# Regrouping token features through DRAM: smaller stores in the consumer's order, fewer and longer loads, and another place in SyncE's queue

## The chip, the cores and the metric

The kernel runs on one core of a Trainium2 chip. The metric is the device time of one execution in microseconds, as the median of several runs.

## The reference

```python
x = x + _layernorm(attn(_layernorm(x), Wq, Wk, Wv, Wo))    # x: (4, 1024, 512)
x = x + _layernorm(ffn(_layernorm(x), gate_cp, up_cp, down_cp))
...
# attn: q = x Wq, k = x Wk, v = x Wv; softmax over the 512 features of (qT k) / 4; times vT; times Wo
# ffn: gate_w, up_w (2048 x 512) and down_w (512 x 2048) are Catmull-Rom splines of 1D control points
w = 0.5 * (2.0 * p1 + (p2 - p0) * f + (2.0 * p0 - 5.0 * p1 + 4.0 * p2 - p3) * f2 + (3.0 * p1 - p0 - 3.0 * p2 + p3) * f3)
inter = silu(hidden @ gate_w.T) * (hidden @ up_w.T)
return inter @ down_w.T
```

## The kernel before

The program has two blocks. `attention_block` works batch by batch (4 batches of 1024 tokens) and writes x1, the result of the first residual, to DRAM. `ffn_block` works on 8 groups of 512 tokens, each of 4 quarters of 128.

The feed-forward part never builds its gate and up weights. A piece of 128 neighbouring inputs of one spline row is a few cubic pieces, so it multiplies the normalised tokens with a small table of features (powers and a window, 8 each for every one of 16 tiles and 4 pieces k of the hidden size), and the result z with unit weights. `TokenFeatures` makes z for one quarter: `stats` and `norm` (VectorE), `high` (ScalarE) and `low` (VectorE) give a split fp16 pair, `turn` transposes it on TensorE, `turn_copy` copies it, `products` multiplies it with the feature table, and `z_high` (line 1031) and `z_low` (line 1062) write `z_hi` and `z_lo`. In these two a partition is one tile t and one feature f (16 x 8 = 128), and the free dimensions are k and token.

The matmuls of `gate_up` (line 1542) want it the other way: a partition for every f, k and kind, the tiles side by side in the free dimension (`z0`, `z1`, used in turn). The data goes through a DRAM tensor, `token_features`. `spill` (lines 989 to 1002) stores one half, 64 partitions, which is 8 of the 16 tiles, in three DMAs of 256 KB: the high features, the window, the low features. Rows there are 4 KB long. `load_z` (lines 1136 to 1147) waits until the three have landed and reads the half back in four DMAs of 32 partitions and 256 KB each (the high features twice), in runs of 1 KB. One group is 1.5 MB out and 2 MB back.

All DMAs are issued by SyncE, in one queue, in the order of the program. In `ffn_block` every engine runs the same `schedule` (line 1236): groups 0 and 1 written out, groups 2 to 5 as a loop over pairs (TensorE alone has them written out, `loop=False`), groups 6 and 7 written out. A group has 16 steps i, in four quads j; in step i TensorE computes the gate and up products of tile i + 2 (from i = 14 on, those of the next group's tiles 0 and 1), moments of the tiles before, and one of 16 `part`s of the group before, a quarter of the down product of one quarter of the tokens. ScalarE applies silu (line 1373) and casts (line 1369), VectorE multiplies (`product`, line 1442), GpSimd makes low parts (line 1328).

SyncE's part of a quad is at lines 1290 to 1300. It loads tokens for features two groups ahead, then, for each quarter q of the group before whose output is due (`EVAC_AT`: q = 0 at i = 6, 1 at 10, 2 at 14, 3 at 2 of the next group), `finish` waits for VectorE's `o_finish` (line 1473) and stores it (line 1271), and `reload` waits until that store has landed and loads x1 of quarter q + 2 into the same slot of `x_res` (line 1267). There are two slots, so `o_finish` of quarter 2 (at i = 14) uses what `reload` of quarter 0 (at i = 6) has loaded:

```python
dve.wait_ge(res2_loaded[q], held(dve, g * 16 + 16))
dve.wait_ge(o_mr, n)
dve.wait_ge(o_normed, n)
```

At the end of quad 1, `regroup` (line 1281) spills both halves of the next group's z and loads both; its first z matmul stands at i = 14, that of the second half at i = 6 of the next group. Group 0 is spilled and half loaded at the end of `attention_block`, among its stores of x1 (lines 286 to 308).

Of the kernel before, what the change touches and what calls it, by code (L numbers as in the profile page):

```python
# [34 lines left out]
P = 128  # L35
# [28 lines left out]
def attention_block(nc, x, wq, wk, wvT, wo, x1, raw_ctrl, unit_ctrl, unit_coef, job_in, s_dram, d_dram,  # L64
# [20 lines left out]
    with ExitStack() as ctx:  # L85
# [116 lines left out]
        last_banks = [chain[:, 3, :], chain[:, 2, :]]  # L202
        assert XR == 4 and NT == 2 * K
# [4 lines left out]
        def _(sp):  # L208
# [40 lines left out]
            def body(b, more):  # L249
# [41 lines left out]
                for t in range(NT):  # L291
# [12 lines left out]
                    if not more and t == 0:  # L304
                        feats.spill(sp, 1, 0)
# [629 lines left out]
class TokenFeatures:  # L935
# [4 lines left out]
    def __init__(self, ctx, nc, K, tiles, spilled):  # L940
# [8 lines left out]
        self.SPILLS = 3  # L949
# [39 lines left out]
    def spill(self, sp, half, g, buf=0):  # L989

        K, high, low = self.K, self.z_parts[buf][0], self.z_parts[buf][1]
        rows = slice(half * P // 2, (half + 1) * P // 2)
        if half == 0:
            sp.wait_ge(self.z_hi_done, (g + 1) * self.Q * 2)
        sp.dma_start(self.spilled[1, rows], high[rows, 0:K, :]).then_inc(self.z_spilled[half], 16)
        sp.dma_start(self.spilled[2, rows], high[rows, K:2 * K, :]).then_inc(self.z_spilled[half], 16)
        if half == 0:  # L1000
            sp.wait_ge(self.z_ready, (g + 1) * self.Q)
        sp.dma_start(self.spilled[0, rows], low[rows, 0:K, :]).then_inc(self.z_spilled[half], 16)
# [89 lines left out]
class FfnInputs:  # L1092
# [43 lines left out]
    def load_z(self, sp, feats, g, par, half):  # L1136

        z = self.z0 if par == 0 else self.z1  # L1140
        tiles = slice(half * self.half, (half + 1) * self.half)
        group = feats.K * POWERS
        sp.wait_ge(feats.z_spilled[half], (g + 1) * feats.SPILLS * 16)
        for at, part in enumerate((0, 1, 2, 1)):
            source = feats.spilled[part, half * P // 2:(half + 1) * P // 2]
            sp.dma_start(z[at * group:(at + 1) * group, tiles, :],  # L1146
                         source.rearrange("(t f) k n -> (f k) t n", f=POWERS)).then_inc(self.z_loaded[par][half], 16)


def ffn_block(nc, x1, feats, ffn_in, d_dram, moments, c_gate, c_up, c_out, out, id16):  # L1150
# [25 lines left out]
    with ExitStack() as ctx:  # L1176
# [59 lines left out]
        def schedule(engine, quad, loop=True):  # L1236
# [8 lines left out]
            if loop:  # L1245
                with engine.Fori(0, GROUPS // 2 - 2) as pair:
                    for par in range(2):
                        group(2 * pair + (2 + par), par, pair + 2, Q, Q, True)
            else:
                for g in range(2, GROUPS - 2):  # L1250
                    group(g, g % 2, g // 2 + 1, Q, Q, True)
# [13 lines left out]
        def _(sp):  # L1265
# [15 lines left out]
            def regroup(g, par, loads_before):  # L1281


                for half in range(2):
                    sp.wait_ge(z_loaded[1 - par][half], loads_before * 64)
                    feats.spill(sp, half, g, 1 - par)
                for half in range(2):
                    ffn_in.load_z(sp, feats, g, par, half)

            def quad(g, par, count, j, made, begun, more):  # L1290
# [4 lines left out]
                for i in range(4 * j, 4 * j + 4):  # L1295
                    for before, q in outputs(g, i, 2):
                        finish(before, q)
                        reload(before, q)
                if j == 1 and not (isinstance(g, int) and g == GROUPS - 1):
                    regroup(g + 1, 1 - par, count)  # L1300
# [228 lines left out]
        def _(pe):  # L1529

            def gate_up(n, i, par, count):


                if i % HALF == 0:
                    pe.wait_ge(z_loaded[par][i // HALF], count * 64)
# [89 lines left out]
            schedule(pe, quad, loop=False)  # L1625
# [185 lines left out]
def feature_tables(units, cols_of_x, K, n_ctrl, n_samples):  # L1811
# [60 lines left out]
    coef, near = coef.transpose(1, 0, 2, 3), near.transpose(1, 0, 2, 3)  # L1872
    coef = np.concatenate([coef.reshape(K * POWERS, 5, -1), near.reshape(K * WINDOW, 5, -1)])
    points = np.concatenate([np.tile(points, (n, 1, 1)) for n in (POWERS, WINDOW)])
# [3 lines left out]
def build(nc, x, wq, wk, wvT, wo, raw_ctrl, unit_ctrl, unit_coef, job_in, moments, features, out):  # L1878
# [9 lines left out]
    z_spill = nc.dram_tensor("token_features", (3, P, hidden // P, 512), F16, kind="Internal").ap()  # L1888
# [59 lines left out]
```

## Time and profile before

| | us |
|---|---|
| median of 3 runs | 761.9 |
| lowest, highest run | 761.78, 769.3 |
| the profiled execution | 769.3 |
| its span, first to last instruction | 767.5 |
| TensorE busy, of the span | 678.7 (88%) |
| VectorE busy, of the span | 534.8 (70%) |
| GpSimd busy, of the span | 440.3 (57%) |
| ScalarE busy, of the span | 373.1 (49%) |
| share of 16 DMA engines | 51.6% |

Times in views are microseconds from the first instruction. PE is a matmul of TensorE, PEld its weight load, DVE VectorE, ACT ScalarE, POOL GpSimd and SP SyncE; a q behind the name is the engine's sequencer, which issues DMAs. `out<-in` names what an instruction writes and reads. A row's duration of a DMA issue is the sequencer's time; the transfer lands later. Releasers of waits are inferred from semaphores.

### The profile page before, as it was taken

The numbers are of one execution on the slowest core, as the hardware profiler recorded it, in microseconds if no ns is written. First come the engines' busy times: TensorE is split into PE (matmuls) and PEld (weight loads), VectorE is DVE, ScalarE is ACT, GpSimd is POOL, SyncE is SP. The second block draws the span as 40 slices with busy tenths as digits, with TensorE's granted clock in tenths as the row PEclk, the third lists the DMA queues.
The fourth block names the chain that finished last, engine by engine and source line by source line (L and its number), as shares of the span: only waits on it lengthen the run. The fifth ranks groups of instructions, "written<-read, shape, count | busy, mean of one in ns | idle before, by whom it ended". The sixth has DMA issues, their size and how long they took to land. (4 is left out here: it accounts for less than half of the span.)

```text
span 767.5 us, 16316 instructions
## 1 busy us (share of the span) xinstructions
PE 678.7 (88%) x5872; PEld 477.2 (62%) x5872; DVE 534.8 (70%) x993; ACT 373.1 (49%) x635; POOL 440.3 (57%) x615
## 2 busy tenths in 40 slices
PE   5897899999999999999747698998988899897996
PEld 3675677878687877777623365555655556564565
DVE  7666763588547963674746688897979999774553
ACT  3532232333233333242336676675766777575641
POOL 5279848456772859801415566464655657465642
PEclk9899899999999999999958899999999999999998
DMA  6814557233651557402883909367393846538212
GB/s 221 308 56 154 189 175 258 86 118 129 211 190 41 178 173 259 125 2 42 234 244 116 214 29 210 94 180 165 118 192 119 191 130 181 132 98 194 70 70 97
DMA packets 65549, 114.98 MB, mean 150 GB/s; under 512 B 12624, under 2 KB 29136, under 8 KB 65488
## 3 DMA queue, kind: packets, MB, share of 16 engines
q1 hardware_dynamic: 65488, 114.16, 51.6%
q8 instruction: 39, 0.64, 0.3%
q14 instruction: 22, 0.18, 0.1%
HBM read 81.76 MB, written 32.37 MB: 149 GB/s over the span
## 5 line engine op out<-in xcount | busy, mean ns | idle before, releaser
L1328 POOL TENSOR_TENSOR act<-inter,act 128x512 f16<-128x512 f32 x128 | 158.6, 1247 | 100.3 <-ACT act L1369 100.3
L1442 DVE SCALAR_TENSOR_TENSOR inter<-ubank,c_up,gated 128x512 f32<-128x512 f32 x128 | 95.5, 746 | 60.6 <-ACT gated L1373 59.9
L1583 PE MATMUL ybank<-down,act 128*128 128x160 f16 x512 | 112.1, 238 | 0.0
L1584 PE MATMUL ybank<-down,act 128*128 128x160 f16 x512 | 111.4, 236 | 0.0
L1585 PE MATMUL ybank<-down,act 128*128 128x160 f16 x512 | 111.4, 236 | 0.0
L1373 ACT ACTIVATE gated<-gbank,c_gate 128x512 f32<-128x512 f32 x128 | 87.8, 686 | 36.0 <-PE gbank L1542 34.3
L1369 ACT CAST act<-inter 128x512 f16<-128x512 f32 x128 | 79.4, 620 | 52.9 <-DVE inter L1442 51.9
L1542 PE MATMUL gbank<-z,s_all 128*32 128x512 f16 x512 | 53.0, 404 | 26.8 <-DMA z<-token_features 15.8
L1583 PEld LDWEIGHTS ybank<-down,act 128*128 128x128 f16 x512 | 50.7, 99 | 36.6 <-issue 32.8
L1542 PE MATMUL ubank<-z,s_all 128*32 128x512 f16 x512 | 52.5, 400 | 11.4 <-DVE inter L1442 10.8
L1584 PEld LDWEIGHTS ybank<-down,act 128*128 128x128 f16 x512 | 50.9, 99 | 3.8
L633 DVE SCALAR_TENSOR_TENSOR tu_lo<-chain,tu_hi 128x512 fp32r<-128x512 f32 x32 | 22.1, 690 | 42.3 <-ACT tu_hi L501 42.2
L1585 PEld LDWEIGHTS ybank<-down,act 128*128 128x128 f16 x512 | 51.0, 100 | 0.0
L369 POOL TENSOR_TENSOR yr<-ymv,eps 128x1 f32<-128x1 f32 x32 | 19.9, 621 | 50.3 <-DVE ymv L717 50.2
L1542 PEld LDWEIGHTS gbank<-z,s_all 128*32 128x32 f16 x512 | 13.2, 93 | 55.2 <-issue 17.1
L501 ACT ACTIVATE tu_hi<-chain 128x512 fp32r<-128x512 f32 x32 | 19.1, 597 | 57.8 <-PE chain L792 57.6
L1473 DVE SCALAR_TENSOR_TENSOR x_res<-y,orr,x_res 128x512 f32<-128x512 f32 x32 | 39.6, 1236 | 8.0 <-ACT y L1391 8.0
L790 PE MATMUL chain<-z_hi 128*128 128x512 f16 (+3 forms) x128 | 37.9, 307 | 8.0 <-DVE z_lo L618 8.0
L1558 PE MATMUL mbank<-act,basis 128*32 128x512 f16 x512 | 42.4, 411 | 0.6 <-POOL act L1328 0.6
L1046 DVE TENSOR_SCALAR xn<-x_ln,hmv,hr 128x512 f32<-128x512 f32 x32 | 40.6, 1269 | 3.2 <-POOL hr L1015 3.2
L501 ACT ACTIVATE ga_hi<-chain 128x512 fp32r<-128x512 f32 (+3 forms) x32 | 16.4, 517 | 52.9 <-PE chain L792 52.9
L411 POOL TENSOR_TENSOR job<-job 128x640 f32<-128x640 f32 x24 | 38.2, 1592 | 1.2 <-DMA job<-job_in 1.2
(195 smaller groups left out, 1965.0 us busy)
## 6 DMA issues: line engine op xcount, KB each, us to landing
x_ln<-x SPq DMA_DIRECT2D x64, 256.0 KB, 3.6
z<-token_features SPq DMA_DIRECT2D x64, 256.0 KB, 6.0
job<-job_in SPq DMA_DIRECT2D x24, 640.0 KB, 4.5
shared<-x SPq DMA_DIRECT2D x32, 256.0 KB, 2.7
x<-shared SPq DMA_DIRECT2D x32, 256.0 KB, 2.0
token_features<-z_hi SPq DMA_DIRECT2D x32, 256.0 KB, 4.1
x_res<-x SPq DMA_DIRECT2D x32, 256.0 KB, 2.7
out<-x_res SPq DMA_DIRECT2D x32, 256.0 KB, 2.1
```

What stands on the lines that cost most here:

```text
L411: pool.tensor_tensor(job[:, k % 2, 0], job[:, k % 2, 0], job[:, k % 2, 1], ALU.mult).then_inc(job_mult, 1)
L1046: dve.tensor_scalar(self.xn[:, 0, :], self.x_ln[:, slot, :], self.hmv[:, 0:1], self.hr[:, 1:2], ALU.subtract, ALU.mult).then_inc(self.h_no ...
L1328: pool.tensor_tensor(hidden[par][:, i, TOK:2 * TOK], inter[:, i % INTERS, :], hidden[par][:, i, 0:TOK], ALU.subtract).then_inc(inter_ready, 1)
L1369: act.copy(hidden[par][:, i, 0:TOK], inter[:, i % INTERS, :]).then_inc(inter_hi_done, 1)
L1373: act.activation(gated[:, slot % 2, :], gbank[:], ACT.Silu, scale=c_gate[:]).then_inc(silu_done, 1)
L1442: dve.scalar_tensor_tensor(out=inter[:, i % INTERS, :], in0=ubank[:], scalar=c_up[:], in1=gated[:, i % 2, :], op0=ALU.mult, op1=ALU.mult). ...
L1473: dve.scalar_tensor_tensor(out=x_res[:, q % 2, :], in0=y[:, q % 2, :], scalar=orr[:, q, 2:3], in1=x_res[:, q % 2, :], op0=ALU.subtract, op ...
L1542: mm = pe.matmul(bank[rows], s_all[:, side, c, w, rows], z[par][:, i // 4 * 4 + u, :], start=True, stop=True)
L1558: mm = pe.matmul(bank[32 * col:32 * col + 32], basis[:, r, 32 * half:32 * half + 32], hidden[par][:, r, part * TOK:(part + 1) * TOK], star ...
L1583: pe.matmul(out, hidden[par][:, r, high], box[:, 0], start=False, stop=False)
L1584: pe.matmul(out, hidden[par][:, r, high], box[:, 1], start=False, stop=False)
L1585: mm = pe.matmul(out, hidden[par][:, r, low], box[:, 0], start=False, stop=False)
```

## The change

`token_features` gets the shape (3, K, 8, 16, 512): kind, k, feature, tile, token, which is the order in which z is read. A spill of a half is now 12 DMAs, one for each kind and k, of 64 partitions x 1 KB; on the DRAM side a row of 1 KB goes to each of 8 tiles and 8 features. `load_z` is two DMAs: 96 partitions (all three kinds) and 32 (the high features again), each in runs of 8 KB; semaphores count 32 instead of 64. In `regroup` the order is: spill of half 0 (12), first six spills of half 1, load of half 0, last six spills of half 1, load of half 1. `reload` of quarter 0 moves from ahead of `regroup` to behind it. At the end of attention the spill of half 1 is spread over tiles 0 and 1, six each. TensorE's groups 2 to 5 become a loop. The host's tables are reordered to fit the new order of rows (not shown).

```diff
                     if not more and t < 3:
                         sp.wait_ge(feats.h_normed, t + 1)
                         feats.load(sp, x1_t, XR + t, t)
-                    if not more and t == 0:
-                        feats.spill(sp, 1, 0)
+                    if not more and t < 2:
+                        feats.spill(sp, 1, 0, t * SPILLS // 2, (t + 1) * SPILLS // 2)
...
-        self.SPILLS = 3
+        self.SPILLS = 3 * K
...
-    def spill(self, sp, half, g, buf=0):
-        K, high, low = self.K, self.z_parts[buf][0], self.z_parts[buf][1]
+    def spill(self, sp, half, g, first=0, last=None, buf=0):
+        K, tiles = self.K, self.spilled.shape[3] // 2
+        high, low = self.z_parts[buf]
         rows = slice(half * P // 2, (half + 1) * P // 2)
-        if half == 0:
-            sp.wait_ge(self.z_hi_done, (g + 1) * self.Q * 2)
-        sp.dma_start(self.spilled[1, rows], high[rows, 0:K, :]).then_inc(self.z_spilled[half], 16)
-        sp.dma_start(self.spilled[2, rows], high[rows, K:2 * K, :]).then_inc(self.z_spilled[half], 16)
-        if half == 0:
-            sp.wait_ge(self.z_ready, (g + 1) * self.Q)
-        sp.dma_start(self.spilled[0, rows], low[rows, 0:K, :]).then_inc(self.z_spilled[half], 16)
+        for n in range(first, self.SPILLS if last is None else last):
+            if half == 0 and n == 0:
+                sp.wait_ge(self.z_hi_done, (g + 1) * self.Q * 2)
+            if half == 0 and n == 2 * K:
+                sp.wait_ge(self.z_ready, (g + 1) * self.Q)
+            part, k = (1, 2, 0)[n // K], n % K
+            source = (low[rows, k, :], high[rows, k, :], high[rows, K + k, :])[part]
+            dest = self.spilled[part, k][:, half * tiles:(half + 1) * tiles, :]
+            sp.dma_start(dest.rearrange("f t n -> t f n"), source).then_inc(self.z_spilled[half], 16)
...
     def load_z(self, sp, feats, g, par, half):
         z = self.z0 if par == 0 else self.z1
         tiles = slice(half * self.half, (half + 1) * self.half)
-        group = feats.K * POWERS
         sp.wait_ge(feats.z_spilled[half], (g + 1) * feats.SPILLS * 16)
-        for at, part in enumerate((0, 1, 2, 1)):
-            source = feats.spilled[part, half * P // 2:(half + 1) * P // 2]
-            sp.dma_start(z[at * group:(at + 1) * group, tiles, :],
-                         source.rearrange("(t f) k n -> (f k) t n", f=POWERS)).then_inc(self.z_loaded[par][half], 16)
+        rows = feats.K * (2 * POWERS + WINDOW)
+        sp.dma_start(z[0:rows, tiles, :], feats.spilled[:, :, :, tiles].rearrange("a k f t n -> (a k f) t n")
+                     ).then_inc(self.z_loaded[par][half], 16)
+        sp.dma_start(z[rows:P, tiles, :], feats.spilled[1, :, :, tiles].rearrange("k f t n -> (k f) t n")
+                     ).then_inc(self.z_loaded[par][half], 16)
...
                 for half in range(2):
-                    sp.wait_ge(z_loaded[1 - par][half], loads_before * 64)
-                    feats.spill(sp, half, g, 1 - par)
-                for half in range(2):
-                    ffn_in.load_z(sp, feats, g, par, half)
+                    sp.wait_ge(z_loaded[1 - par][half], loads_before * 32)
+                feats.spill(sp, 0, g, buf=1 - par)
+                feats.spill(sp, 1, g, 0, feats.SPILLS // 2, buf=1 - par)
+                ffn_in.load_z(sp, feats, g, par, 0)
+                feats.spill(sp, 1, g, feats.SPILLS // 2, buf=1 - par)
+                ffn_in.load_z(sp, feats, g, par, 1)
...
                 for i in range(4 * j, 4 * j + 4):
                     for before, q in outputs(g, i, 2):
                         finish(before, q)
+                        if j != 1:
+                            reload(before, q)
+                if j == 1:
+                    if not (isinstance(g, int) and g == GROUPS - 1):
+                        regroup(g + 1, 1 - par, count)
+                    for before, q in outputs(g, 6, 2):
                         reload(before, q)
-                if j == 1 and not (isinstance(g, int) and g == GROUPS - 1):
-                    regroup(g + 1, 1 - par, count)
...
-            schedule(pe, quad, loop=False)
+            schedule(pe, quad)
...
-    z_spill = nc.dram_tensor("token_features", (3, P, hidden // P, 512), F16, kind="Internal").ap()
+    z_spill = nc.dram_tensor("token_features", (3, hidden // P, POWERS, tiles, 512), F16, kind="Internal").ap()
```


## Rows read from the trace of the kernel before

**Rows 1.** The cores' spans and clocks.

```profile
core 0: 767.5 us, clock 0.955
```

**Rows 2.** Waits: engine, line, waited for: us in total, times, longest. TensorE's, then SyncE's.

```profile
PE gbank L1542 <- DMA z<-token_features: 15.8, 7, 4.1
...
SPq L338 <- DMA x<-shared: 5.3, 1, 5.3
```

**Rows 3.** Timeline of ScalarE at 551 us; chain of waits from 420 us.

```profile
551.19 0.60 ACT L1031 ACTIVATE z_hi<-turned 128x512 f16<-128x512 f32 x1
...
419.44 1.08 ACT z_hi L1031 x2
```

**Rows 4.** Timeline of SyncE, 547 to 578 us: start, us, line, transfer, count.

```profile
550.85 0.35 SPq L1271 DMA_DIRECT2D out<-x_res  x1
553.09 0.33 SPq L1267 DMA_DIRECT2D x_res<-x  x1
553.56 0.46 SPq L998 DMA_DIRECT2D token_features<-z_hi  x1
554.05 0.60 SPq L999 DMA_DIRECT2D token_features<-z_hi  x1
...
559.36 6.18 SPq L1146 DMA_DIRECT2D z<-token_features  x8
...
573.72 0.36 SPq L1267 DMA_DIRECT2D x_res<-x  x1
```

**Rows 5.** Chain of waits: start us, us, what, in two turns.

```profile
429.18 6.09 DMA z<-token_features
...
562.50 6.17 DMA z<-token_features
```

**Rows 6.** Timeline of TensorE, 563 to 577 us: idle time before in brackets.

```profile
568.71 0.62 PE L1542 MATMUL gbank<-z,s_all 128*32 128x512 f16 x4 [2.28 <-DMA z<-token_features]
...
572.94 0.40 PE L1542 MATMUL gbank<-z,s_all 128*32 128x512 f16 x4
```

**Rows 7.** Windows: PE, PEld, DVE, ACT, POOL busy (count), PEclk, DMA share, GB/s.

```profile
568.40:571.80 3.40, 3.09 (x26) 1.73 (x27) 1.81 (x3) 1.91 (x3) 2.10 (x5) 0.51 1.14 219
612.00:616.00 4.00, 2.92 (x48) 2.18 (x52) 3.50 (x9) 2.21 (x4) 2.94 (x7) 1.00 1.15 225
```

**Rows 8.** Line 246, attention's small stores, 300 to 320 us: duration ns, landing.

```profile
L246 SPq DMA_DIRECT2D unit_features<-s_out x8: 606/608/643, 302.5 to 317.7; - x8
...
DMA to landing us min/median/max: 2.0/2.3/3.5
```

**Rows 9.** Loads of 128 partitions: timeline, landing of lines 213 and 225 (min/median/max).

```profile
0.74 1.81 SPq L213 DMA_DIRECT2D x_ln<-x  x4
...
DMA to landing us min/median/max: 2.8/3.2/3.5
...
DMA to landing us min/median/max: 5.3/6.5/7.9
```

**Rows 10.** Line 1146, the eight z loads of 559 to 566 us.

```profile
L1146 SPq DMA_DIRECT2D z<-token_features x8: 303/452/1114, 559.4 to 565.1; - x8
...
DMA to landing us min/median/max: 5.2/6.0/7.8
```

**Rows 11.** Timeline of VectorE, 569 to 577 us.

```profile
570.81 0.75 DVE L1473 SCALAR_TENSOR_TENSOR x_res<-y,orr,x_res 128x512 f32<-128x512 f32 x1
574.11 0.75 DVE L1442 SCALAR_TENSOR_TENSOR inter<-ubank,c_up,gated 128x512 f32<-128x512 f32 x1 [2.55 <-ACT gated L1373]
```

**Rows 12.** Timeline of SyncE at the end of attention.

```profile
355.82 0.49 SPq L998 DMA_DIRECT2D token_features<-z_hi  x1
...
363.98 0.37 SPq L296 DMA_DIRECT2D x<-shared  x1
```

**Rows 13.** Line 929, TensorE's loop over attention's batches: duration ns min/median/max.

```profile
L929 PEldq ALU_OP  x3: 32/32/32, 128.1 to 297.6; - x3
L929 PEldq COMPARE_BRANCH  x3: 76/220/243, 128.2 to 297.7; - x3
```

More of the change, by code:

```diff
@@ L202, in attention_block @@
         last_banks = [chain[:, 3, :], chain[:, 2, :]]
+        SPILLS = feats.SPILLS
         assert XR == 4 and NT == 2 * K
@@ L1234, in ffn_block, with schedule @@
         block = ctx.enter_context(nc.Block())
-        def schedule(engine, quad, loop=True):
+        def schedule(engine, quad):
             def group(g, par, count, made, begun, more):
@@ L1244, in schedule @@
             group(1, 1, 1, Q, Q, True)
[L1245 to L1251, printed above, removed]
+            with engine.Fori(0, GROUPS // 2 - 2) as pair:
+                for par in range(2):
+                    group(2 * pair + (2 + par), par, pair + 2, Q, Q, True)
             group(GROUPS - 2, 0, GROUPS // 2, 2, 1, False)
@@ L1534, in gate_up @@
                 if i % HALF == 0:
-                    pe.wait_ge(z_loaded[par][i // HALF], count * 64)
+                    pe.wait_ge(z_loaded[par][i // HALF], count * 32)
                 side, c = i // HALF, i % HALF
@@ L1871, in feature_tables @@
     features = np.stack([high, low, pick.astype(np.float16)], 1)
-    coef, near = coef.transpose(1, 0, 2, 3), near.transpose(1, 0, 2, 3)
     coef = np.concatenate([coef.reshape(K * POWERS, 5, -1), near.reshape(K * WINDOW, 5, -1)])
-    points = np.concatenate([np.tile(points, (n, 1, 1)) for n in (POWERS, WINDOW)])
+    points = np.concatenate([np.repeat(points, n, axis=0) for n in (POWERS, WINDOW)])
     return features, points, coef.astype(np.float32)
```

## Prediction

> **What bounds the kernel now.** I read the granted clock and span first, then the table of waits, then one group's turn in the timelines of SyncE, ScalarE, TensorE and VectorE, and last the issue and landing times of DMAs of other shapes. The profiled core spans 767.5 us at a mean clock of 0.955 [rows 1]; its execution took 769.3 us, and the median of the three runs is 761.9 us, so I sum differences on the profiled execution and put them on the median. In the second half TensorE is the busiest engine, and the wait that ends last there is on a transfer: the first gate matmul of a group waits for `z<-token_features` 7 times, 15.8 us together, 4.1 us at most [rows 2].
>
> One turn shows the chain. Call T0 the end of the last `z_hi` of a group: 551.19 + 0.60 = 551.79 [rows 3]. SyncE could store from then on, but it stands in `reload` for the output store issued at 550.85, loads `x_res` at 553.09 and issues the first spill at 553.56 [rows 4], T0 + 1.8. Six spills take until 559.36 (T0 + 7.6), then come the eight z loads [rows 4]. The fourth, issued at 562.50, lands 6.17 us later at 568.67 [rows 5], T0 + 16.9, and TensorE starts the new group at 568.71 after 2.28 us idle [rows 6]. After such a wait the clock is granted at half, 1.2 instead of 2.4 GHz (0.51 over 3.4 us; 1.00 behind the one short wait at 613) [rows 7]: half of 3.4 us, 1.7 us more. So the wait and its clock cost some 4 us a group, and all seven at most 15.8 + 6 x 1.7 = 26 us. That is what a better regrouping can win.
>
> **The change, part by part.**
> *The wait ahead of the spill goes (six groups; group 0 has no outputs yet).* `finish` of quarter 0 stays ahead, its `reload` goes behind the whole of `regroup`. The first spill starts at T0 instead of T0 + 1.8: 1.8 us earlier.
>
> *Spills: 24 issues of 64 KB for 6 of 256 KB.* Ahead of the first z load now stand 12 + 6 = 18 issues. The nearest rows are DMAs of 64 partitions: the second spill took 0.60 us on a queue that was idle before the first (the one of 554.05, [rows 4]), and 32 KB stores of 64 partitions 0.61 us each, min to max 0.606 to 0.643 [rows 8]. Size does not set this, so I take 0.64 us from one to the next. The low end is loads of 128 partitions: four span 1.81 us [rows 9], 0.46 from one to the next. The high end is a queue that pushes back: six spills in 5.8 us, 0.97 each. 18 issues are 11.5 us (8.3 to 17.5), against 5.8 before. Bytes are equal, but SyncE feeds 64 KB in 0.64 us, 102 GB/s, where six spills before fed 270.
>
> *Loads: 2 issues a half for 4, with runs of 8 KB for 1 KB, and 96 rows in the first.* The fastest 1 MB weight load over 128 partitions landed in 5.3 us [rows 9], and four 256 KB loads there land 0.69 us apart (2.12 + 3.5 less 0.74 + 2.8, over 3), where the eight z loads of 32 partitions land (565.1 + 7.8 less 559.36 + 5.2) / 7 = 1.2 apart [rows 4, 9, 10]. So 5.5 us from issue to landing of a half, bounds 5.0 and 9.3 (today, 559.36 to 568.67). Half 0 lands at T0 + 11.5 + 5.5 = T0 + 17.0 against T0 + 16.9. What the earlier start and the better loads give, the longer issue takes back: TensorE's wait stays. (By the issue cost alone, 0.46 would land it at T0 + 13.8 and end the wait.) The Trainium skill, page "SBUF — State Buffer", section "Door 1: The DMA port swizzle", has a rule for this: 32 or 64 partitions reach 8 of 16 ports, some 218 GB/s, and only 128 reach all. The 1.2 us per 256 KB of z loads agrees. By its 27.2 GB/s a port, 1 MB over all ports would move in an estimated 2.4 us; the sum by that page would have half 0 land about a microsecond sooner.
>
> *Half 1 and the moved `reload`.* This is where I see the price. SyncE issues both loads of half 0 (to T0 + 12.5), six more spills (to T0 + 16.3), whose packets stand in the same queues behind 1 MB of z that lands at T0 + 17, then waits for them: T0 + 19 (a lone store lands in 2.0 [rows 8]; bounds 18.3 and 21). Load 1 goes out at T0 + 19, and only then, at about T0 + 20, `load_res` of quarter 2, behind that 1 MB: it lands at T0 + 19 + 5.5 + 0.7 = T0 + 25.2. Before, the same load was out at 553.09, T0 + 1.3. It is needed by `o_finish` of quarter 2 at step 14, which ran at 570.81, T0 + 19.0 [rows 11]. Behind it in VectorE's order stands `product` of the new group's tile 1, and without that product TensorE can't write `ubank` for tile 2, while the casts, the low parts and z_lo queue up as well. That product ran at 574.11 after 2.55 us idle [rows 11], T0 + 22.3, so `o_finish` has 2.55 us to spare. Now it can start at T0 + 25.2 + 0.75 = T0 + 26.0: 3.7 us later. TensorE, whose tiles came at 568.71 and 572.94 [rows 6], stands still for most of it, a second time in the group. I add 1.0 for the clock (0 to 1.7). 4.7 us a group, six groups (1 to 6): +28.
>
> *Group 0's turn.* T0 is 419.44 + 1.08 = 420.52, spills start at once, and half 0 lands at 429.18 + 6.09 = 435.27 [rows 3, 5], T0 + 14.8. T0 + 17.0 is 2.2 us later: +2.
>
> *The end of attention.* Spill 0 is 12 issues from 355.82: 12 x 0.64 ends at 363.5, and the next store went out at 363.98 [rows 12], so x1's own pace hides it; without that cover it costs up to 6 us. Nine more issues at tiles 0 and 1 delay two stores by 1.7 to 3.3 us, made up by tile 4. The first z half loads faster, and SyncE's last wait there, 5.3 us for x1's stores behind it [rows 2], shortens: -1.5 in all (-2.5 to +4).
>
> *TensorE's loop.* Groups 2 to 5 become a loop passed twice. A register operation of TensorE takes 32 ns and a branch 220 (76 to 243) [rows 13]. Some 5 a step over 64 steps are 10 us if nothing hid them; matmuls already queued hide them, since the array, not the issue, sets the pace. I take +0.5 (0 to 10). The reordered tables move no work.
>
> Sum: 28 + 2 - 1.5 + 0.5 = +29. On the profiled execution 798, on the median 761.9 + 29 = **791 us**.
>
> **Rivals.**
> 1. *The regrouping wins.* If issues go out at 0.46 and the queues drain at the 128-partition pace, 3.75 MB take 15 x 0.69 = 10.4 us, plus 2 for the first landing, plus some 4 for two turns from store to load: x_res lands near T0 + 16.5, below the T0 + 18.3 at which a group without waits needs it (22.3 less 2.3 of wait, 1.0 of clock and 0.75). Then both TensorE's wait and the half clock go: 4 us a turn over six turns, 761.9 - 24 = 738. For it: the bytes allow it. Against it: every DMA of 64 partitions cost 0.6 to issue.
> 2. *One wait for the other.* Issues near 0.5: half 0 lands at T0 + 9 + 5.2 = 14.2 and the z wait is gone, but x_res lands near T0 + 21.5, 2 to 3 us too late, with its own drop of the clock. Gain and loss of about 4 us a group: 762.
> 3. *The spills run on fewer queues (slower still).* A spill writes 8 tiles x 8 rows on the DRAM side. If it is spread over 8 engines instead of 16, each moves 8 KB a spill. A z load gave each of 16 engines 16 KB in 1.2 us, so 8 KB take 0.6, or 1.2 if two of them meet in one place: 0.8 a spill, which decides once it is above the issue cost. Half 0 lands at T0 + 14.4 + 5.5 = 20, the last six spills wait behind it to 25, x_res lands at 31: 9.5 later and 1 for the clock, 6 x 10.5 + 5 = 68: about 828. The rule stands in the Trainium skill, page "DMA: Bandwidth & Descriptors", section "Why a DMA increments its semaphore by 16 and not by 1": a DMA runs on the largest number of engines up to 16 that divides the slowest dimension of both sides, which is 8 here. No row of before shows a DMA with such a side.
>
> **How the numbers follow.** Forecast 0.49, rival 1 0.20, rival 2 0.19, rival 3 0.12. The forecast's own bounds are 774 (landing and turn at their low ends) to 812. The range leaves out the lower half of rival 1 and the upper half of rival 3: 740 to 822. About 1% can be told from no change here (7.6 us). Faster: rival 1 and a part of rival 2 (it spreads from 750 to 770), 0.23. Same: most of the rest of rival 2 and the forecast's foot, 0.15. Slower: 0.62.
>
> **What would show it.** Right: spills 0.6 us apart; first z load at T0 + 11 to 12; a new wait of VectorE at L1473's instruction for `x_res<-x`, six times, 5 us or more; TensorE waiting for `inter` at tile 2; z waits of TensorE still at 2 us. Wrong: spills under 0.5 us apart, z waits gone, or `x_res` landing before T0 + 18.

## The result, and the profile after

| | before | after |
|---|---|---|
| median, us | 763.35 | 811.33 |
| lowest, highest run | 761.78, 769.3 | 810.61, 813.33 |
| runs | 4 | 4 |
| ratio, 95% interval | | 1.0618 [1.0555, 1.068] |
| the profiled execution, its span | 769.3, 767.5 | 814.72, 812.9 |

The changed kernel is slower by 48 us. The core's clock and span, to be read beside [rows 1]:

```profile
core 0: 812.9 us, clock 0.929
```

The waits (us in total, times, longest) that answer to [rows 2], with those that are new or have grown:

```profile
DVE x_res L1476 <- DMA x_res<-x: 44.4, 6, 8.2
...
PE ubank L1545 <- DVE inter L1445: 29.4, 16, 4.8
PE gbank L1545 <- DMA z<-token_features: 28.7, 7, 6.4
...
PE gbank L1545 <- issue: 5.4, 1, 5.4
```

VectorE's wait for `x_res` is new, six times, and TensorE then waits for VectorE's product (`ubank` for `inter`). The wait for z has stayed seven waits but has nearly doubled, from 15.8 us. The last row is a wait that nothing in the profile releases; it stands where TensorE's new loop branches back.

The same turn as in [rows 3 to 6, 11]. ScalarE's last `z_hi` ends at T0 = 565.72 + 0.60 = 566.32:

```profile
565.72 0.60 ACT L1034 ACTIVATE z_hi<-turned 128x512 f16<-128x512 f32 x1
```

SyncE's timeline from there:

```profile
566.34 4.92 SPq L1005 DMA_DIRECT2D token_features<-z_hi  x8
571.30 2.41 SPq L1005 DMA_DIRECT2D token_features<-z_lo  x4
573.75 3.63 SPq L1005 DMA_DIRECT2D token_features<-z_hi  x6
577.52 0.36 SPq L1145 DMA_DIRECT2D z<-token_features  x1
577.92 0.43 SPq L1147 DMA_DIRECT2D z<-token_features  x1
578.39 1.20 SPq L1005 DMA_DIRECT2D token_features<-z_hi  x2
579.63 2.41 SPq L1005 DMA_DIRECT2D token_features<-z_lo  x4
586.29 0.31 SPq L1145 DMA_DIRECT2D z<-token_features  x1
586.64 0.43 SPq L1147 DMA_DIRECT2D z<-token_features  x1
587.37 0.36 SPq L1264 DMA_DIRECT2D x_res<-x  x1
```

Eighteen spills from 566.34 to 577.38, 0.61 us each. Load 0 is out at T0 + 11.2 (11.2 to 11.3 in five of the seven turns, 12.0 and 12.4 in the other two), load 1 at T0 + 20.0, `load_res` at T0 + 21.1. Landings, counted from the start of the issue: the second DMA of half 0 (577.92), then `load_res` (587.37):

```profile
DMA to landing us min/median/max: 6.4/6.4/6.4
...
DMA to landing us min/median/max: 6.8/6.8/6.8
```

So half 0 of z lands at 584.3, T0 + 18.0, and `x_res` at 594.2, T0 + 27.9. TensorE and VectorE take them up at once (idle time before in brackets):

```profile
584.47 0.40 PE L1545 MATMUL gbank<-z,s_all 128*32 128x512 f16 x4 [3.51 <-DMA z<-token_features]
...
588.87 0.40 PE L1545 MATMUL gbank<-z,s_all 128*32 128x512 f16 x4
...
596.49 0.62 PE L1545 MATMUL gbank<-z,s_all 128*32 128x512 f16 x4 [5.43 <-issue]
```

```profile
594.21 0.75 DVE L1476 SCALAR_TENSOR_TENSOR x_res<-y,orr,x_res 128x512 f32<-128x512 f32 x1 [7.82 <-DMA x_res<-x]
594.87 0.74 DVE L1445 SCALAR_TENSOR_TENSOR inter<-ubank,c_up,gated 128x512 f32<-128x512 f32 x1
```

Tile 2 of the new group starts 7.6 us after tile 1 instead of 2.1. TensorE falls to half clock twice in a turn, behind the z wait and behind this one. The windows (PE, PEld, DVE, ACT, POOL busy and count, then the clock):

```profile
584.40:589.00 4.60, 4.53 (x48) 3.69 (x52) 0.75 (x1) 1.91 (x3) 1.72 (x2) 0.63 0.50 139
...
596.40:599.90 3.50, 3.41 (x22) 1.22 (x23) 2.88 (x5) 1.98 (x4) 1.16 (x1) 0.50 0.39 142
```

TensorE's starts give the account. I took the start of every tile's first gate matmul from the timelines of both kernels and split the span into four parts (us). "The split" below is this table, and the same sums for other runs:

| | before | after | more |
|---|---|---|---|
| up to group 0's tile 0 | 391.4 | 392.1 | +0.7 |
| tile 15 to the next group's tile 1, seven turns (the z wait and the clock behind it) | 57.2 | 72.6 | +15.5 |
| tile 1 to tile 5, groups 2 to 7 (`x_res`, its clock, the loop) | 66.9 | 97.0 | +30.0 |
| all the rest | 252.1 | 251.3 | -0.8 |
| span | 767.5 | 812.9 | +45.4 |

Nearly a third of this is no idle time but the clock acting on the same work. From 380 us on, the window of before, then that of after: TensorE's busy time grows by 14 us with the same matmuls.

```profile
380.00:767.50 387.50, 324.46 (x3933) 200.78 (x3931) 288.93 (x486) 243.26 (x408) 209.69 (x284) 0.93 0.56 143
```

```profile
380.00:812.90 432.90, 338.50 (x3934) 206.27 (x3932) 287.36 (x487) 244.49 (x408) 209.74 (x284) 0.89 0.45 129
```

### The profile page after: what moved, and what is told of

Read it like the earlier page. It is cut to its first block and busy times, and to the rows that moved or that the text cites. A ratio compares the mean times of both kernels' runs of the same rounds, so it can differ in the third digit from the quotient of the medians.

```text
span 812.9 us, 16523 instructions
## 1 busy us (share of the span) xinstructions
PE 692.6 (85%) x5872; PEld 482.2 (59%) x5872; DVE 533.7 (66%) x993; ACT 374.3 (46%) x635; POOL 441.7 (54%) x615
## 2 busy tenths in 40 slices
DMA packets 60687, 115.01 MB, mean 141 GB/s; under 512 B 12880, under 2 KB 25296, under 8 KB 58576
## 5 line engine op out<-in xcount | busy, mean ns | idle before, releaser
L1586 PE MATMUL ybank<-down,act 128*128 128x160 f16 x512 | 115.4, 243 | 0.0
L1587 PE MATMUL ybank<-down,act 128*128 128x160 f16 x512 | 114.6, 242 | 0.0
L1588 PE MATMUL ybank<-down,act 128*128 128x160 f16 x512 | 114.2, 241 | 0.0
L1545 PE MATMUL gbank<-z,s_all 128*32 128x512 f16 x512 | 54.7, 418 | 45.4 <-DMA z<-token_features 28.7
L1545 PE MATMUL ubank<-z,s_all 128*32 128x512 f16 x512 | 55.3, 422 | 29.8 <-DVE inter L1445 29.4
L1586 PEld LDWEIGHTS ybank<-down,act 128*128 128x128 f16 x512 | 52.0, 102 | 40.0 <-issue 36.8
L1476 DVE SCALAR_TENSOR_TENSOR x_res<-y,orr,x_res 128x512 f32<-128x512 f32 x32 | 39.2, 1225 | 52.4 <-DMA x_res<-x 44.4
L1587 PEld LDWEIGHTS ybank<-down,act 128*128 128x128 f16 x512 | 52.2, 102 | 4.6 <-issue 1.4
L1588 PEld LDWEIGHTS ybank<-down,act 128*128 128x128 f16 x512 | 52.5, 102 | 0.0
L1561 PE MATMUL mbank<-act,basis 128*32 128x512 f16 x512 | 45.3, 435 | 0.6 <-POOL act L1331 0.6
```

The lines of the kernel that those rows point to most:

```text
L1476: dve.scalar_tensor_tensor(out=x_res[:, q % 2, :], in0=y[:, q % 2, :], scalar=orr[:, q, 2:3], in1=x_res[:, q % 2, :], op0=ALU.subtract, op ...
L1545: mm = pe.matmul(bank[rows], s_all[:, side, c, w, rows], z[par][:, i // 4 * 4 + u, :], start=True, stop=True)
L1561: mm = pe.matmul(bank[32 * col:32 * col + 32], basis[:, r, 32 * half:32 * half + 32], hidden[par][:, r, part * TOK:(part + 1) * TOK], star ...
L1586: pe.matmul(out, hidden[par][:, r, high], box[:, 0], start=False, stop=False)
L1587: pe.matmul(out, hidden[par][:, r, high], box[:, 1], start=False, stop=False)
L1588: mm = pe.matmul(out, hidden[par][:, r, low], box[:, 0], start=False, stop=False)
```

## The experiments

Twelve kernels, measured in three batches (e1, e2, e4, e5; e3, e8, f, g; e9 to e12). Each batch has its own runs of the kernel before (medians 765.31, 763.23 and 766.09 us), so across batches it is the ratios that compare.

| run | us | ratio to before | z wait of TensorE, 7 turns | `x_res` wait of VectorE |
|---|---|---|---|---|
| before | 763.35 | 1 | 15.8 | none |
| after | 811.33 | 1.0618 | 28.7 | 44.4 |
| e1 after, reload ahead | 802.17 | 1.0515 [1.0472, 1.0557] | 39.8 | none |
| e9 after, reload in the middle | 792.32 | 1.0344 [1.0307, 1.0381] | 31.5 | none |
| e10 after, half by half | 771.51 | 1.0043 [1.0007, 1.0078] | 16.6 | 3.4 |
| e3 after, TensorE written out | 815.43 | 1.0661 [1.0601, 1.0721] | 29.2 | 47.1 |
| e2 before, reload behind | 763.37 | 0.9972 [0.9939, 1.0005] | 10.1 | 18.4 |
| e8 before, TensorE's loop | 765.01 | 1.0016 [0.998, 1.0053] | 14.4 | none |
| e4 before, 24 spills, 16 engines | 809.97 | 1.059 [1.0535, 1.0645] | 48.8 | none |
| e5 before, 24 spills, 8 engines | 801.76 | 1.0514 [1.0457, 1.0572] | 43.5 | none |
| f after, 12 whole spills | 771.69 | 1.0111 [1.0039, 1.0183] | 22.4 | none |
| e11 before, reload between | 767.34 | 1.001 [0.9969, 1.005] | 17.2 | none |
| e12 before, 3 whole spills | 755.7 | 0.986 [0.9819, 0.9902] | 10.2 | none |
| g the same, reload between | 748.1 | 0.9766 [0.9728, 0.9804] | 0.5 | none |

### The place of the reload (e1, e2, e9)

**e1**: the changed kernel with `reload` of quarter 0 back ahead of `regroup`.

```diff
                         finish(before, q)
-                        if j != 1:
-                            reload(before, q)
+                        reload(before, q)
```

> The changed kernel with the reload of quarter 0 ahead of regroup again. Theory (two waits: late z and late x_res): VectorE's waits for x_res (44.4 us over six groups in the changed kernel) are gone and the second stall of TensorE with its half clock too, while the spills start 1.8 us later in six groups, so that TensorE's z waits grow from 28.7 to about 39 us. Per group +3.5 against before instead of +7: 785 to 790 us. Rival (the moved reload costs nothing because TensorE is held by the late z anyway): z waits grow by the same 1.8 us a group and the time goes up, to 815 to 825.

The `x_res` wait is gone, yet by the ratios only 8 us came back: the z wait rose from 28.7 to 39.8 us, because SyncE again stands 1.6 to 2 us in `reload` before the first of 18 issues. By the split, tile 1 to 5 gave back 23.4 us and the turns took 10.7 more. The edit trades one stall for the other; it does not price the first by itself. The z wait came out as expected (39.8 for 39), the time 12 us above. The expectation had left out the loop's edge: group 4 takes 17.4 us from tile 1 to 5, the groups beside it 11.6. The rest of this miss is not traced.

**e2**: the kernel before, with `reload` moved behind `regroup` and nothing else (the reverse edit, on line 1298 of before).

> The kernel before with only the reload of quarter 0 moved behind regroup, six spills of 256 KB and eight z loads as they were. Theory: spills start at T0, half 0 lands at T0 + 15.1 instead of T0 + 16.9, TensorE's z waits fall from 15.8 to about 6 us; x_res lands near T0 + 20, 0 to 2 us after it is needed, a short wait of VectorE six times. Net gain of 1 to 3 us a group: 745 to 757. Rival (moving the reload is harmful by itself): VectorE waits 4 us or more for x_res six times and the time is 775 or more.

No difference, and a miss of the expectation: z came earlier (wait 10.1 for 15.8) but `x_res`, now behind 2 MB of z, made VectorE wait 18.4 us. The same trade, here at zero sum. It resembles the prediction's rival 2, with the old spills and with part of the z wait left.

**e9** puts the reload where it delays neither:

```diff
                 ffn_in.load_z(sp, feats, g, par, 0)
+                for before, q in outs:
+                    reload(before, q)
                 feats.spill(sp, 1, g, feats.SPILLS // 2, buf=1 - par)
```

> The changed kernel with the reload of quarter 0 issued right behind the loads of half 0, ahead of the last six spills; nothing goes ahead of half 0 that did not before. Theory (two stalls a group that add up: z late, and x_res late behind the second half; this takes the second away and leaves the first as it is): x_res lands 1 to 3 us behind half 0 of z, VectorE does not wait for it, TensorE's z waits stay at 6 to 7 us in all seven turns, and 5 us in each of six groups go: 778 to 785 us. Rival (the order only pushes time about: what x_res gains, half 1 or the next z loses): 795 to 805, like the run with the reload ahead.

Between the two theories. The `x_res` wait is gone while z comes only slightly later than in the changed kernel (half 0 at T0 + 18.6 for 18.0). The turn of group 4, half 0's last DMA (569.60) and `load_res` (570.33):

```profile
DMA to landing us min/median/max: 7.0/7.0/7.0
...
DMA to landing us min/median/max: 6.7/6.7/6.7
```

The ratio falls from 1.0618 to 1.0344, 21 us. That is what the late `x_res` is shown to cost in the time. It is less than the 30 us of the split for two reasons that the trace shows: the z wait grew by 2.8 us, and the 5 us of the loop's edge, which had lain under the `x_res` stall, came into the open (tile 1 to 5 of group 4 took 16.8 us, of groups 2, 3, 5 and 6 each 11.6 to 11.7):

```profile
PE gbank L1549 <- issue: 5.1, 1, 5.1
```

### TensorE's loop (e8, e3)

**e8**: the kernel before, with `schedule(pe, quad)`. **e3**: the changed kernel with groups 2 to 5 written out for TensorE.

> The kernel before with TensorE's groups 2 to 5 as a loop, nothing else. Theory (the branch back costs about 5 us once, and the entry and the end of the loop less than 1 each): 768 to 771 us, ratio 1.006 to 1.009, one wait of about 5 us of TensorE that no engine releases, at the start of group 4. Rival (hidden behind queued matmuls): below 1.001.

> The changed kernel with one thing undone: TensorE's groups 2 to 5 are written out again. Theory (the loop's branch back, at the edge from group 3 to group 4, costs TensorE some 5 us because its queue runs dry there, and in the changed kernel part of it falls into a time in which it waits anyway): 804 to 808 us, against 811 of the changed kernel, and the wait 'gbank <- issue' at the start of group 4 is gone. Rival (the loop is hidden as the prediction had it): 810 to 812, and group 4 begins as late as before.

The gap is there, in the right place. TensorE's timeline in e8, tiles 0, 1 and 2 of group 4:

```profile
568.52 0.40 PE L1542 MATMUL gbank<-z,s_all 128*32 128x512 f16 x4 [2.06 <-DMA z<-token_features]
...
571.32 0.40 PE L1542 MATMUL gbank<-z,s_all 128*32 128x512 f16 x4
...
577.63 0.40 PE L1542 MATMUL gbank<-z,s_all 128*32 128x512 f16 x4 [4.10 <-issue]
```

But the time moved by 1.0016 with an interval across 1, and undoing the loop in the changed kernel gained nothing (ratio 1.0661 against 1.0618, in different batches). Both expectations missed. In e8's profiled execution tiles 1 to 5 cost 4.3 us more and the seven turns 4.6 us less, since the clock did not fall behind several of its z waits (the first tile of group 4 takes 2.8 us here, 4.2 in [rows 6]). The window over e8's first tile of group 4, to be read beside the first of [rows 7]:

```profile
568.40:571.80 3.40, 3.28 (x52) 2.19 (x52) 1.84 (x3) 1.94 (x4) 2.54 (x5) 1.00 1.16 204
```

Whether that is chance or follows from the loop the runs do not tell. For e3 the traces do show why nothing came back: in the changed kernel the loop's idle time lies under the `x_res` stall. VectorE's product ends at 594.87 + 0.74 = 595.61 and TensorE starts at 596.49, so only some 0.9 of the 5.4 us is the loop's own, and the six groups' tile 1 to 5 together take 97.3 us in e3 for 97.0. Where no stall covers it, in e1 and e9, the edge costs 5 to 6 us. So the loop is no cause of the 48 us, though its idle time is real.

### The small spills and the engines they use (e4, e5)

**e4** is the kernel before with 24 spills of 64 KB in the changed kernel's order, in the old layout of DRAM, with the old loads and the reload ahead:

```diff
-        sp.dma_start(self.spilled[1, rows], high[rows, 0:K, :]).then_inc(self.z_spilled[half], 16)
...
+            sp.dma_start(self.spilled[part, rows, k, :], source).then_inc(self.z_spilled[half], 16)
```

**e5** is e4 with a gap of 1 KB behind each tile in DRAM, so that the DRAM side of a spill is 8 tiles x 8 rows, as in the changed kernel:

```diff
-            sp.dma_start(self.spilled[part, rows, k, :], source).then_inc(self.z_spilled[half], 16)
+            dest = self.spilled[part, tiles, 0:POWERS * K, :].rearrange("t (f k) n -> t f k n", k=K)[:, :, k, :]
+            sp.dma_start(dest, source).then_inc(self.z_spilled[half], 16)
```

> The kernel before with its spills cut as in the change (12 of 64 KB a half, six of half 1 behind the first z loads), but into the old order in DRAM, where the 64 rows are one dimension; old z loads, reload ahead. Theory (the issue of 18 spills, 0.61 to 0.64 us each whatever their engines, is what delays z): first z load at T0 + 1.8 + 11.3 = T0 + 13, half 0 lands 7.3 later at T0 + 20.3 against T0 + 16.9 before; z waits of TensorE near 38 us; 785 to 792 us. Rival (the count of issues is cheap when a DMA has 16 engines, 0.46 each): z lands at T0 + 17.5, 765 to 770.

> As e4_small16, with a gap of 1 KB in DRAM after every tile's rows, so that a spill's DRAM side is 8 x 8 rows instead of 64; nothing else differs. If the fewer engines of such a DMA cost time (each moves 8 KB instead of 4), spills are issued more than 0.65 us apart or land later: the SyncE wait ahead of the second z loads grows by 2 us or more a group, and the time is 5 to 25 us above e4_small16. If SyncE's issue of 0.6 us hides it, both agree within 4 us, and packets under 512 B fall by 8 a spill.

The packets show what the layout does. From the page, e4 and then e5:

```profile
DMA packets 77070, 114.99 MB, mean 142 GB/s; under 512 B 14928, under 2 KB 43728, under 8 KB 77008
```

```profile
DMA packets 75534, 114.99 MB, mean 144 GB/s; under 512 B 13392, under 2 KB 42192, under 8 KB 75472
```

The smallest packets are 1536 fewer, 8 for each of 192 spills, with all else equal. Between the kernel before (12624) and e4 (14928) they are 2304 more, 16 for each of the 144 added spills. So every spill of e4 ran on 16 engines and every one of e5 on 8. The changed kernel's 12880 fit 8 as well (192 x 8 less 48 x 16 for the spills, 32 x 16 fewer for the loads, is 256 more than before). The rule behind rival 3 (the Trainium skill, page "DMA: Bandwidth & Descriptors", section "Why a DMA increments its semaphore by 16 and not by 1") holds by this count. Its price does not: e5 is not slower than e4 but, if anything, faster (801.76 for 809.97 us, though the intervals of the ratios overlap). The issues are a little shorter. The last four spills of the turn, in e4 and then in e5:

```profile
586.88 2.51 SPq L1003 DMA_DIRECT2D token_features<-z_lo  x4
```

```profile
580.72 2.41 SPq L1005 DMA_DIRECT2D token_features<-z_lo  x4
```

The eight engines do show in the landing. SyncE's wait for the last spill, ahead of the second half's loads, in e4 and then in e5 (us in total, times, longest):

```profile
SPq L1147 <- DMA token_features<-z_lo: 19.4, 7, 2.9
```

```profile
SPq L1149 <- DMA token_features<-z_lo: 24.8, 7, 3.7
```

That is 0.8 us more a turn, at a place where no other engine waits. Both runs miss their expectation. e4 is 18 us above its range: the first load left at T0 + 14.1 for the 13 expected, half 0 landed at T0 + 21.7 for 20.3, and the z wait was 48.8 us for 38. e5, expected level with e4 or above it, came out 8 us below. With the old layout's loads and the reload in its old place, 24 spills in the changed order put 36 to 45 us on the kernel.

e5 and e1, measured together, also price the new loads. From e5 to e1 the loads go from four of 1 KB runs to two of 8 KB runs, and TensorE gets its loop; spills, their order and the reload's place are the same. The times agree (801.76 and 802.17 us). By the split, the turns take 4.6 us less and tile 1 to 5 takes 6.8 us more, most of it the loop's edge. A half of z takes 7.4 to 7.6 us from its first issue to landing in e5 and 6.7 to 7.1 in e1, so the new loads save some 0.5 us a half. Of the 48 us, some 39 are therefore there with the small spills and their order alone, reload ahead; the moved reload adds the last 8.

### The form of the spills (f, e12, e11, g)

If 18 short issues ahead of the load are what costs, fewer and wider ones must pay. **f** is the changed kernel with 12 spills of 128 KB over all 128 partitions and the reload between spills and loads:

```diff
-            source = (low[rows, k, :], high[rows, k, :], high[rows, K + k, :])[part]
+            source = (low[:, k, :], high[:, k, :], high[:, K + k, :])[part]
```

> The changed kernel (its layout in DRAM, its two loads a half, TensorE's loop) with 12 spills of 128 KB over all 128 partitions for 24 of 64 KB over 64, and the reload of quarter 0 between the spills and the loads. Theory (18 issues of 0.61 us ahead of the first z load, and a reload behind 2 MB of z, are what the change costs): 12 issues of 0.46 to 0.61 us are 5.5 to 7.3 us, the first half of z lands at T0 + 15 to 17, no wait for x_res, 765 to 778 us with some 5 us of it from the loop. Rival (it is the form of the loads and stores in the new layout that is slow in the queues, whatever their number): z lands later than T0 + 19 and the time stays over 790.

**g** is the kernel before with three spills of 512 KB over all partitions, one semaphore for both halves, and the reload in between:

```diff
+        sp.dma_start(self.spilled[1], high[:, 0:K, :]).then_inc(self.z_spilled[0], 16)
+        sp.dma_start(self.spilled[2], high[:, K:2 * K, :]).then_inc(self.z_spilled[0], 16)
+        sp.wait_ge(self.z_ready, (g + 1) * self.Q)
+        sp.dma_start(self.spilled[0], low[:, 0:K, :]).then_inc(self.z_spilled[0], 16)
...
                 feats.spill(sp, 0, g, 1 - par)
+                for before, q in outs:
+                    reload(before, q)
                 for half in range(2):
                     ffn_in.load_z(sp, feats, g, par, half)
```

> The kernel before with its old layout, but each of the three spills of a group takes all 128 partitions and 512 KB (3 issues in place of 6, one semaphore for both halves), and the reload of quarter 0 goes out behind these three and ahead of the z loads. Theory (the late z comes from 64-partition spills ahead of the loads, and what the reload must not have ahead of it is z loads): the last spill has landed 5 to 6 us after the last z_hi, the first half of z at T0 + 13 to 14.8, TensorE's wait for z goes or falls below 1 us a group, x_res is in time: 735 to 750 us. Rival 1 (the bytes of the spills set the time, not the form, so z lands at T0 + 16 to 17): 758 to 764. Rival 2 (the second half of the spills now stands ahead of the first loads and delays them): 765 to 775.

**e11** is g's order with the six old spills, **e12** is g's spills with the reload ahead as before.

> The kernel before, its six spills of 64 partitions and 256 KB unchanged, with only the reload of quarter 0 moved between the spills and the z loads. If the place of the reload is what made the whole-partition version fast: the first spill starts at T0, the first half of z lands at T0 + 15, 748 to 753 us. If it is the form of the spills (128 partitions, 512 KB): no difference to before or little, 758 to 763.

> Three spills of 512 KB over 128 partitions, with the reload of quarter 0 ahead of them as in the kernel before. If the form of the spills is what made that version fast: first spill at T0 + 1.8, z at T0 + 15, 749 to 754 us. If it is the place of the reload: 758 to 763. The two runs together give the share of each edit in the 15 us that both made.

g came out as expected and beats the kernel before by 2.3% (interval 2.0 to 2.7%). f's time did too, but its step only in part: the 12 issues took 8.3 us (547.36 to 555.65) for the 5.5 to 7.3 expected, and half 0 landed at T0 + 17.3 to 17.9 in the six groups with a reload, past the 15 to 17 expected. e12 ended 1.7 us above its range and e11 4 us above the range for no difference; the kernel before was at 766.09 in their batch, and by the ratios e12 is faster and e11 the same. SyncE's timeline in g (T0 = 543.05) and the landings of half 0's four z loads, the last of them issued at 550.07:

```profile
543.08 0.33 SPq L998 DMA_DIRECT2D token_features<-z_hi  x1
543.46 0.42 SPq L999 DMA_DIRECT2D token_features<-z_hi  x1
543.93 0.79 SPq L1001 DMA_DIRECT2D token_features<-z_lo  x1
545.00 0.94 SPq L1266 DMA_DIRECT2D x_res<-x  x1
...
548.72 4.79 SPq L1145 DMA_DIRECT2D z<-token_features  x8
```

```profile
DMA to landing us min/median/max: 3.6/4.8/6.4
```

All 1.5 MB of z are in DRAM when SyncE issues the first load, 5.6 us after the first spill: 279 GB/s. In e11 the six spills of the same bytes start at 550.14, and the last, issued at 554.45, lands 4.8 us later, at 559.2:

```profile
550.14 0.46 SPq L998 DMA_DIRECT2D token_features<-z_hi  x1
...
554.45 1.18 SPq L1002 DMA_DIRECT2D token_features<-z_lo  x1
```

```profile
DMA to landing us min/median/max: 4.8/4.8/4.8
```

That is 9.1 us and 173 GB/s, 0.62 of g's pace. A stretch in the middle of the stores, before any z load is out, gives the same ratio (DMA share and GB/s are the last two numbers), in e11 and then in g, where the load of `x_res` is in the sum too:

```profile
552.00:556.00 4.00, 4.00 (x61) 2.71 (x59) 3.94 (x9) 2.98 (x5) 1.74 (x3) 1.00 0.99 225
```

```profile
544.50:548.50 4.00, 4.00 (x58) 2.67 (x56) 3.94 (x8) 2.54 (x5) 1.84 (x2) 1.00 1.00 364
```

So stores of 64 partitions and 256 KB drain at 0.62 of the pace of stores of 128 partitions and 512 KB. No run changes the partitions at equal size. The Trainium skill, page "SBUF — State Buffer", section "Door 1: The DMA port swizzle", has 64 partitions reach half of the ports, and gives 196 GB/s for them against 328 for 128 partitions, at 1 MiB. The trace agrees with that ratio of 0.60. TensorE's wait for z in g (15.8 us in [rows 2]):

```profile
PE gbank L1549 <- DMA z<-token_features: 0.5, 1, 0.5
```

The two edits of g separate: the spills alone 0.986 (e12), the reload's place alone 1.001 (e11, no difference), both 0.9766. A likely reading, not tested by itself: the place is worth something only once the spills drain before the loads want to go. In e11 the z load leaves at T0 + 6.9, 0.7 us earlier than before, while the last of the six 64-partition spills are still draining (until T0 + 9.1), and half 0 lands no earlier (T0 + 17.1 for 16.9).

### Half by half (e10)

The changed kernel with the order 12 spills of half 0, load 0, reload, 12 spills of half 1, load 1:

```diff
                 feats.spill(sp, 0, g, buf=1 - par)
-                feats.spill(sp, 1, g, 0, feats.SPILLS // 2, buf=1 - par)
                 ffn_in.load_z(sp, feats, g, par, 0)
-                feats.spill(sp, 1, g, feats.SPILLS // 2, buf=1 - par)
+                for before, q in outs:
+                    reload(before, q)
+                feats.spill(sp, 1, g, buf=1 - par)
```

> The changed kernel with the order: 12 spills of half 0, its two loads, the reload of quarter 0, 12 spills of half 1, its two loads. SyncE now stands still while half 0's last spill lands, but six spills fewer are ahead of its load. Theory (the number of 0.61 us issues ahead of the first load sets when z comes): load at T0 + 9 to 9.5 in place of 11.2, half 0 landed at T0 + 14.5 to 16, TensorE's z wait 0 to 2 us a group, no wait for x_res: 757 to 767 us. Rival (the load's own time of 6.9 us and the second half's 12 late issues keep z late): 775 or more.

A small miss, 771.5 for 757 to 767: the load leaves as expected, 9.0 us behind the first spill (550.79 to 559.83), and then takes 6.9 us, as in the changed kernel (6.8). Still, by the ratios this order alone takes away 44 of the 48 us. All 24 small spills, the new layout and the loop are in it, so what costs is what stands ahead of the first load and of the reload, not how many spills there are. The loop's edge shows here as 2.3 us in group 4.

```profile
550.79 4.92 SPq L1005 DMA_DIRECT2D token_features<-z_hi  x8
555.76 2.41 SPq L1005 DMA_DIRECT2D token_features<-z_lo  x4
559.83 0.34 SPq L1145 DMA_DIRECT2D z<-token_features  x1
...
560.94 0.36 SPq L1264 DMA_DIRECT2D x_res<-x  x1
```

## Why the prediction was right, and where it missed

It had the sign and the main mechanism, a late `x_res` on top of a z that comes no earlier. It left the z wait itself almost as it was, and there it was wrong. The sum was +29 us, 791 us; the median moved by +48 to 811, at the top of the forecast's own bounds (774 to 812), and the profiled span by +45.4. Term by term, against the split:

- **The wait ahead of the spill goes.** Right: first spill at T0 + 0.03.
- **Issues.** 0.64 forecast, 0.61 measured; the first load at T0 + 11.2, forecast 11.5, though at 12.0 and 12.4 in two turns.
- **Load of a half: the step that failed.** Forecast 5.5 us from issue to landing, taken from the fastest 1 MB weight load and four x loads [rows 9]; measured 6.8 (577.52 to 584.3), and 6.9 to 7.4 in the same turn of e9, e10 and f. Half 0 landed at T0 + 18.0, not 17.0, and 16.9 was before. "What the earlier start and the better loads give, the longer issue takes back" was therefore 1.1 us short in this turn. The choice was too near the low bound of 5.0 to 9.3. The upper one, the old loads' 9.3, had part of its time from what stood in the queues: the same four loads took 7.8 in g (548.72 to 556.5) and 7.4 in e5. So runs of 8 KB for 1 KB bought some 0.5 us a half (e5 against e1).
- **The z turns.** Forecast +2 for group 0 and nothing for the others; the split shows +3.4 for group 0 and +12.1 for the six others. This is most of what the sum missed. Half 0 landed 0.8 to 2.7 us later than before in these six turns, 9.2 us together: the longer load in all, and the later first load in two. The turn that had full clock before (613 us, [rows 7]) has half clock after and gave 5.2, with 2.7 of later landing in it.
- **The moved reload.** Forecast `x_res` at T0 + 25.2; measured 27.9. Load 1 and `load_res` left about a microsecond later than forecast, and this load too took 6.8 from its issue. VectorE's product came 6.2 us later, not 3.7 (T0 + 28.5 against 22.3), but TensorE had started its group 1.2 us later, so the stall seen from tile 1 grew less: 30.0 / 6 = 5.0 us a group, against 4.7. The term of +28 was +30 in the trace, loop's edge and clock included. So close an agreement is part luck: `x_res` was 2.7 us later than forecast, and the later start of TensorE hid about half of that. What the step is worth in the time depends on where the load goes instead: 21 us right behind load 0 (e9), 8 us ahead of the spills (e1). That a late `x_res` stalls VectorE and then TensorE, six times, holds.
- **The clock.** Put at 1.0 a group; TensorE's busy time grew by 14.0 us in all, 2.3 for each of six groups: with two stalls a turn the half clock comes twice.
- **Attention's end.** Forecast -1.5; group 0 started 0.7 later.
- **The loop.** Forecast +0.5 (0 to 10). It shows 5.4 us idle once, nearly all of it under the `x_res` stall. The stated cover (matmuls already queued) fails at the branch back; the bounds of 0 to 10 hold the 5 to 6 us of e1 and e9.

The errors of the terms add up: 13.5 on the z turns, 2.2 at the start, 2 on the reload, less 0.8 elsewhere and 0.5 for the loop, some 16 of the 45.

Of the rivals, the first (regrouping wins) is what g does by another edit: with z in time, seven turns take 37.7 us for 57.2, and the median falls by 15. The condition the prediction gave for it, issues at 0.46, was not met. The second, one wait for the other, is close to what e2 showed, at 763 us for 762, though there the z wait only fell to 10.1 us. The third had its mechanism right (8 engines) and its price wrong (0.8 us on the last spills' landing, nothing in the time, e5); its own sum, 761.9 + 68, gives 830 and not 828. What stays open: how much of g's faster stores is the partitions and how much the size, and when the clock falls behind a short wait.

## What to carry to other kernels

When a store and a load of the same data share one queue, count the issues ahead of the first load, here 0.61 to 0.64 us each for 64 and 128 KB, and put everything that is not needed first behind that load, with the small loads that others wait for right behind it. Make stores from SBUF cover all 128 partitions and be few: three of 512 KB over 128 beat six of 256 KB over 64 by 1.4% here, and twenty-four of 64 KB, eighteen of them ahead of the first load, lost 5 to 6%. When you move a load behind a bulk transfer to speed the bulk up, find its reader and its deadline first; here that trade came out at zero with the old spills (e2), and with the small ones it cost 21 us against the better place (e9).

## What was not expected of the hardware

- Stores of 64 KB on 8 engines cost the kernel nothing against 16 (801.76 and 809.97 us): four issues took 2.41 against 2.51 us, and only the wait for the last landing grew, by 0.8 us a turn.
- Longer runs in DRAM hardly quickened the loads: from first issue to landing of 1 MB, 6.7 to 7.1 us in runs of 8 KB over 96 and 32 partitions (e1), 7.4 to 7.6 in runs of 1 KB over 32 (e5).
- TensorE's branch back to a loop of two groups left it idle once, for 4.1 to 5.4 us in four kernels (after, e1, e8, e9) and 2.3 and 2.7 in e10 and f, where a branch took 0.22 us in [rows 13].
- The length of a short z wait did not tell whether the clock fell: one of 2.06 us left it at full in e8, one of 2.28 us halved it in the kernel before [rows 6, 7], and in e11 one of 2.46 us left it at full (657.7 us) and one of 2.08 us halved it (612.3 us, 0.54).
